# Wide attentions: where the context rows are put in the order of the value products

### What does this kernel compute?

```python
q = layernorm(x) @ Wq
k, v = ctx @ Wk, ctx @ Wv
p = softmax(q @ k.T * dim_head ** -0.5, over the keys, masked)
x = x + tanh(gate) * ((p @ v) @ Wo + b)
```

### Which lines change?

POOL's function `spread` goes. SP issues four transfers from SBUF to SBUF for each unit instead: for `ch` and for `cl` one with the blocks 0 and 1 of each tile and one with block 0 again. Each counts 16 on a semaphore of the unit's parity, and TensorE waits for 64 more of it before the unit's first value product. SP issues them for the first two units when their low parts are there, and for each later unit when the last value product of the unit two before it is done. Before POOL writes `ch` and `cl` anew, it waits for the transfers that read them.

```diff
@@ -479,7 +479,7 @@
 
     norm = Norm(c, pre + "ln", hn, bias_row, twice=null)
     sem = lambda n: c.sem(pre + n)
-    mask_in, cs_in, spread_ready = sem("mask_in"), sem("cs_in"), sem("spread")
+    mask_in, cs_in, spread_in = sem("mask_in"), sem("cs_in"), [sem(f"spread{u}") for u in range(2)]
     w_high, w_low = sem("w_high"), sem("w_low")
     ht_full, ht_out, hq_high, hq_low, high, low = (sem(n) for n in ("ht_full", "ht_out", "hq_high", "hq_low", "high", "low"))
     v_full, v_done, k_full, k_done, q_full, q_done = (sem(n) for n in ("v_full", "v_done", "k_full", "k_done", "q_full", "q_done"))
@@ -535,12 +535,26 @@
             if boot:
                 boot.sync_second(sp)
 
+            def spread(un):
+
+                for src, dst in ((ch, vh), (cl, vl)):
+                    rows = src[un.u][0:DC, :].bitcast(FP).rearrange("c (t b k) -> c t b k", b=2, k=S)
+                    copies = dst[un.u][0:DC, :, :, :].bitcast(FP)
+                    sp.dma_start(copies[:, :, 0:2, :], rows).then_inc(spread_in[un.u], 16)
+                    sp.dma_start(copies[:, :, 2, :], rows[:, :, 0, :]).then_inc(spread_in[un.u], 16)
+
+            for un in (first, second):
+                sp.wait_ge(low, un.k + 1)
+                spread(un)
+
             def body(it, last):
                 for u in range(2):
                     un = Unit(it, u, passes)
+                    sp.wait_ge(low, un.k + 3)
                     if not (u == 1 and isinstance(it, int) and it == units // 2 - 2):
-                        sp.wait_ge(low, un.k + 3)
                         load(cs, cs_in, un.next().next().next())
+                    sp.wait_ge(v_full, un.k * 4 + 4)
+                    spread(un.next().next())
 
             n = units // 2
             body(0, False)
@@ -558,6 +572,7 @@
             def split(un, raw=cs):
                 if raw is cs:
                     pool.wait_ge(cs_in, (un.k - 1) * 16)
+                    pool.wait_ge(spread_in[un.u], un.it * 64)
                 G.tensor_tensor(ch[un.u][0:DC, :], raw[0:DC, :], c.zero[0:DC, 0:GT], ALU.add).then_inc(high, 1)
                 pool.wait_ge(high, un.k + 1)
                 G.tensor_tensor(cl[un.u][0:DC, :], raw[0:DC, :], ch[un.u][0:DC, :].bitcast(FP), ALU.subtract).then_inc(low, 1)
@@ -566,15 +581,6 @@
 
                 pool.wait_ge(hq_high, g + 1)
                 G.tensor_tensor(hl[i], hT, hh[i].bitcast(FP), ALU.subtract).then_inc(hq_low, 1)
-
-            def spread(un, part):
-
-                pool.wait_ge((high, low)[part], un.k + 1)
-                src, dst = ((ch, vh), (cl, vl))[part]
-                st = src[un.u][0:DC, :].bitcast(FP).rearrange("c (t b k) -> c t b k", b=2, k=S)
-                zero = c.zero[0:DC, :].rearrange("c (t b k) -> c t b k", b=2, k=S)
-                G.tensor_tensor(dst[un.u][0:DC, :, 0:2, :], st, zero, ALU.add)
-                G.tensor_tensor(dst[un.u][0:DC, :, 2, :], st[:, :, 0, :], zero[:, :, 0, :], ALU.add).then_inc(spread_ready, 1)
 
             def scale_probs(n, un, t):
 
@@ -600,16 +606,13 @@
                 boot.pool_first(pool)
             if boot:
                 norm.rstd(pool, 0)
-            spread(first, 0)
             split_rows(0, 0)
             norm.rstd(pool, 1)
-            spread(first, 1)
             if null:
                 norm.rstd(pool, 1, 1)
             else:
                 split_rows(1, 1)
             scale_probs(0, first, 0)
-            spread(second, 0)
 
             def body(it, last):
                 for u in range(2):
@@ -636,16 +639,11 @@
                             split(un.next().next())
                         if t == 0 and not null and not prior and u == 0:
                             norm.rstd(pool, 2)
-                        if t == 1 and not end:
-                            spread(un.next(), 1)
                         if null and prior and u == 1:
                             if t == 2:
                                 add(it - 1)
                             if t == 3:
                                 add_rows(it - 1)
-                        if t == 3 and not last:
-                            pool.wait_ge(v_full, n + 1)
-                            spread(un.next().next(), 0)
                         if t == 2 and not null and not prior and u == 0:
                             if boot:
                                 pool.wait_ge(boot.rows_ready, 1)
@@ -682,7 +680,7 @@
             def value_job(un, t, out):
 
                 if t == 0:
-                    te.wait_ge(spread_ready, un.k * 2 + 2)
+                    te.wait_ge(spread_in[un.u], un.it * 64 + 64)
                 for e in range(2):
                     at = (un.p * 2 + e) * NJ * DH
                     lhs = [v[un.u][0:VR, t, e:e + 2, :].rearrange("c b k -> c (b k)") for v in (vh, vl)]
```

### Where does the old version spend its time?

One profiled execution on the slowest core, in us unless ns is written; L12 is line 12 of the kernel. 1 busy time (PEld: TensorE's weight loads), 2 busy tenths in 40 slices (PEclk: granted clock), 3 DMA queues, 4 the chain that ended last, 5 costly groups with the idle time before them and its releaser, 6 DMA issues. The chain is left out here.

```text
span 3080.6 us, 89544 instructions
## 1 busy us (share of the span) xinstructions
PE 2901.3 (94%) x34642; PEld 2264.9 (74%) x34642; DVE 2225.0 (72%) x5778; ACT 1579.8 (51%) x2906; POOL 1182.4 (38%) x1274
## 2 busy tenths in 40 slices
PE   7999799999998999859997999999998999999978
PEld 6888545555546888746666888888886888888864
DVE  6777666666655666568887777788766788878766
ACT  6777311211113777537774333333336777777756
POOL 6677200000003777564450000000004677777753
PEclk9999899999999999979998999999998999999989
DMA  5000166666661000011111333323330000000001
GB/s 157 20 10 8 62 187 178 182 181 179 184 169 35 12 10 10 2 52 27 25 26 57 111 105 104 105 97 96 106 112 16 12 10 9 9 10 10 10 1 55
DMA packets 110872, 211.98 MB, mean 69 GB/s; under 512 B 18738, under 2 KB 30450, under 8 KB 110195
## 3 DMA queue, kind: packets, MB, share of 16 engines
q1 hardware_dynamic: 110194, 208.98, 22.8%
q10 hardware_dynamic: 512, 0.92, 0.1%
HBM read 198.29 MB, written 5.77 MB: 66 GB/s over the span
## 5 line engine op out<-in xcount | busy, mean ns | idle before, releaser
L384 PE MATMUL ps<-parts 128*128 128x512 f32 (+3 forms) x1568 | 623.3, 398 | 34.1 <-DVE parts L1002 18.2
L385 PE MATMUL ps<-parts 128*128 128x512 f32 (+3 forms) x1568 | 565.1, 360 | 0.0
L386 PE MATMUL ps<-parts 128*128 128x512 f32 (+3 forms) x1568 | 563.7, 359 | 0.0
L318 POOL TENSOR_TENSOR rstd<-mv,eps 128x4 f32<-128x4 f32 x106 | 21.2, 200 | 998.4 <-DVE mv L301 998.2
L1941 ACT ACTIVATE work<-ps 128x512 f32<-128x512 f32 x272 | 162.5, 598 | 441.9 <-PE ps L386 441.7
L384 PEld LDWEIGHTS ps<-parts 128*128 128x128 f32 (+2 forms) x1568 | 299.4, 191 | 106.3 <-ACT work L837 26.4
L582 POOL TENSOR_TENSOR work<-work 128x512 f32<-128x512 f32 x256 | 266.9, 1043 | 278.1 <-DVE work L972 278.1
L386 PEld LDWEIGHTS ps<-parts 128*128 128x128 f32 (+2 forms) x1568 | 298.8, 191 | 46.0
L385 PEld LDWEIGHTS ps<-parts 128*128 128x128 f32 (+2 forms) x1568 | 301.2, 192 | 20.6
L1906 PEld LDWEIGHTS ps<-early,work 128*128 128x128 f32 x2176 | 281.5, 191 | 18.8 <-DVE pause L1995 0.3
L1906 PE MATMUL ps<-early,work 128*128 128x128 f32 x2176 | 288.0, 275 | 0.1
(11 more groups left out here) (296 smaller groups left out, 6072.6 us busy)
## 6 DMA issues: line engine op xcount, KB each, us to landing
work<-gate_rows SPq DMA_DIRECT2D x128, 512.0 KB, 5.7
work<-expert_rows SPq DMA_DIRECT2D x512, 128.0 KB, 2.9
work<-gate_rows SPq DMA_DIRECT2D x128, 256.0 KB, 7.0
work<-in_ctxT SPq DMA_DIRECT2D x72, 192.0 KB, 2.4
out<-x SPq DMA_DIRECT2D x16, 256.0 KB, 2.3
work<-work SPq DMA_DIRECT2D x224, 16.0 KB
work<-work SPq DMA_DIRECT2D x16, 128.0 KB, 2.3
early<-in_l0f_w SPq DMA_DIRECT2D x1, 1536.0 KB
```

Source lines behind the costliest of these rows:

```text
L384: T.matmul(out, lh, rh, start=True, stop=False)
L385: T.matmul(out, lh, rl, start=False, stop=False)
L386: return T.matmul(out, ll, rh, start=False, stop=True)
```

### What were the times without the change?

| | before |
|---|---|
| time, median of 3 runs | 3075.03 us (3073.38 to 3079.5) |
| profiled execution, its own time | 3082.58 us |
| its span | 3080.6 us |
| PE busy | 2901.3 us (94%) |
| DVE busy | 2225.0 us (72%) |
| ACT busy | 1579.8 us (51%) |
| POOL busy | 1182.4 us (38%) |
| DMA packets, data | 110872, 211.98 MB |

### What happened to the run time?

Run time went up by 0.61%.

| | before | after |
|---|---|---|
| time, median | 3075.03 us (3073.38 to 3079.5, 5 runs) | 3096.09 us (3090.32 to 3098.17, 5 runs) |
| ratio, 95% interval | | 1.0061 (1.005 to 1.0073) |
| profiled execution, its own time | 3082.58 us | 3097.16 us |
| its span | 3080.6 us | 3095.2 us |
| POOL busy | 1182.4 us | 932.2 us |

The change makes the kernel slower by 0.6%, about 19 us by the ratio. POOL has 250 us less work. The profiled execution of the kernel before was one of its longer ones, so the two spans differ by 14.6 us only.

What follows compares the result with a forecast made beforehand. The prediction took TensorE to bound the wide attentions; 3075 us plus 10 us for the late first value product minus 3 us from a shorter POOL queue and less disturbed DVE gave 3082 us, range 3073 to 3092 us.

Steps and rivals of the forecast that it cites:

- TensorE bounds the steady state: Steady stretches of layers 0 and 6: TensorE busy 279.9 of 285 and 577.8 of 580 us, so nearly all POOL savings are off-path.
- The new transfers have a whole unit's time: Steady state: transfers have near 19 us before their values are wanted, so they add nothing.
- The first value product is late by 9 to 12 us: Start of layer 0: four transfers queue behind the last x load, land at 30 to 33 us; 10 us taken.
- Only that start costs anything: Whole kernel: 10 us lost at layer 0's start, no delay at starts of layers 2 and 6; sum 3082 us.
- A shorter POOL queue and a less disturbed DVE give back 3 us: POOL's queue, and DVE at the starts of the stages: may give back 0 to 5 us, 3 taken.
- The way to the other side: Strongest counter-case: first transfers not held up by loads, probabilities earlier everywhere, 5 us gain, 3070 us; no separate chance given.

### Why the time came out so, and where the prediction missed

The main cause of the slowdown is SP's order of issue in layer 0, not the moving of the data. It acts in two places. First, the first unit's four transfers stood in one queue behind the last load of x, and TensorE waited 9.9 us for them; with that load issued behind the transfers the ratio to the kernel before fell from 1.0061 to 1.0023, and the kernel took 3084.06 us beside 3077.15. Second, SP's new wait for a value product held back 30 weight loads (by 19 us, from 57.65 to 76.83 us) and the load of a later unit's context behind them. That stopped POOL for 7.9 us and TensorE for 4.1 us. With these loads at the end of the layer as well, the ratio was 0.9995 (0.9985 to 1.0004), 3075.81 us beside 3076.14. By the ratios the first is worth 0.38% (12 us) and the second, with the first out of the way, 0.28% (9 us). The place of the loads matters by itself: with the first cured and the loads moved ahead of SP's wait instead, TensorE waited 5.2 us for a later unit's transfers, now behind the loads, and the ratio was 1.0014.

I forecast 3082 us, in a range from 3073 to 3092; it took 3096.09 us. Point by point:

- *TensorE bounds the steady state, so 255 us less of POOL bring nearly nothing there.* Right. The same matmuls of layer 6 took 582.8 us before and 582.7 us after, those of layer 2 264.8 and 264.7 us, while POOL's work in 580 us of layer 6 fell from 411 to 297 us.
- *The new transfers have a whole unit's time, so they add nothing in the steady state.* Right while SP is free to issue them, and the starts of layers 2 and 6 show no wait for a transfer either. Where 30 loads stood ahead of them in SP's stream, one unit's transfers were 5.2 us late all the same.
- *The first value product is late by 9 to 12 us, since its transfers queue behind the load of x.* Right in the cause and nearly in the size: the load lands at about 26.8 us, the first value product starts at 29.37 us with 9.9 us of idle time before it, and 11.7 us were lost in that stretch. The price of the pieces was too high: I took 74 ns of an engine for each, 7 us for the four transfers. In the packet records of that stretch those of 256 B take about 23 ns and those of 512 B about 44 ns, so 768 of each over 16 engines are (768 x 23 + 768 x 44) / 16 = 3.2 us. TensorE also was ready 1.6 us sooner, so part of the agreement is luck. And the step has a part that I did not have: SP was held for 12.90 us in issuing the first of the four and could issue the others only from 22.53 us. How much of the delay is SP's and how much the queue's, no run separates. The Trainium skill (DMA: Bandwidth & Descriptors, "Two DMAs through the same engine are not ordered") says that the descriptors of one queue of one DMA engine start in order, though they may finish out of it. The trace fits this, with pieces wanted at 19.5 us that moved only from 24.7 us on, when the load was nearly through; it does not test it, as SP's issue ended only at 22.5 us.
- *Only that start costs anything; the sum is 3075 + 10 - 3 = 3082 us.* This is the step that failed. The diff shows that the wait on the last value product stands in SP's first two units, ahead of the 30 weight loads, and SP's row of the loads (57.65 us to about 88.6 us) was there to be read. I asked when each transfer would be wanted, but not what else SP issues behind the new wait, so a second stall was put at nothing. It cost 6.6 us in the stretch where POOL splits a later unit's context (4.1 us of idle time and the rest at the lower clock). With that term the sum would have been 3089 us. Of what was still missing, the first stall measured 11.7 us where I took 10, and the gain of 3 us does not show in the measured time: 3075 + 11.7 + 6.6 is 3093 us, and 3075 us times the ratio of 1.0061 is 3094.
- *A shorter POOL queue and a less disturbed DVE give back 3 us.* The traces have such gains in layer 0, in all five kernels without the copies: 1.5 and 1.0 us at two places where TensorE had waited 0.8 us for POOL, so that the term was of the right kind there and 2.5 us in size. Another 1.6 us before the first scores come with an earlier rise of TensorE's pace, whose cause is open. Elsewhere there is next to nothing: at the start of layer 2 the kernel after is 0.7 us faster over one stretch (30.3 to 29.6 us over the same matmuls) and slower by as much just ahead of it. The measured time shows no gain: with both stalls removed, the interval of the ratio is 0.9985 to 1.0004, which holds 1 and does not exclude 3 us.
- *The way to the other side, at 3070 us: the transfers aren't held up, and an earlier POOL helps everywhere by 5 us.* With nothing held up (the load of x behind the transfers, the weight loads last) the kernel took 3075.81 us, and 5 us of gain lie outside the interval. The first half of it can be had; an earlier POOL helps in layer 0 and not in the steady work.

What remains open is the clock. A stretch of 6.8 us at half clock (1.2 GHz for 2.4) begins in or just behind an idle time in five of the six kernels: in the kernel after (from 115.1 us), in the kernel before (from 76.5 us), with only the load of x moved (from 102.2 us), with only the weight loads moved, ahead of SP's wait (from 83.7 us), and with both of these (from 89.4 us). The kernel without either stall, the weight loads last, has none between 30 and 320 us. The idle times are 1.9 to 5.2 us long; yet 1.9 us of idle time at 87 us in the kernel after brought none. That makes the cost of a stall larger than its idle time, but which stall brings one was not isolated, and the time of the kernel with the weight loads moved alone (3093.97 us, the same ratio of 1.0061 as with nothing moved) stays partly unexplained for that reason.

### What carries over to other kernels?

When work moves from a compute engine to transfers, read the whole stream of the issuing engine, not only the transfers: a wait put into it delays every load behind it, and a long row of loads delays every transfer behind it. Where the first transfers share a queue with the loads of the inputs, as here, what is wanted first must be issued first, and loads that nobody wants soon go to the end. And 250 us of work taken off an engine brought next to nothing, because TensorE bounds the steady work: the gain to expect is that of the few waits that end on that engine or on one that it slows, here 2.5 us.

### What did the runs show of the hardware beyond that?

- DVE's scalings of 128x128 tiles (`tensor_scalar`) ran slower while POOL's copies ran. Timeline of the kernel before, DVE and POOL:

```profile
8.33 1.26 POOL L576 TENSOR_TENSOR parts<-parts,zero 96x512 fp32r<-96x512 f32 x1
8.39 2.50 DVE L310 TENSOR_SCALAR hn<-x,mv,rstd 128x128 f32<-128x128 f32 x4 [0.31 <-POOL rstd L320]
...
39.67 3.75 DVE L241 TENSOR_SCALAR rows<-rows,tg 128x128 f32<-128x128 f32 x6
40.79 1.27 POOL L576 TENSOR_TENSOR parts<-parts,zero 96x512 fp32r<-96x512 f32 x1
42.02 0.73 POOL L577 TENSOR_TENSOR parts<-parts,zero 96x256 fp32r<-96x256 f32 x1
43.35 0.67 DVE L970 TENSOR_REDUCE work<-work 128x8 f32<-128x512 f32 x1
```

  and of the kernel after, where POOL has no copies to do:

```profile
8.40 1.11 DVE L310 TENSOR_SCALAR hn<-x,mv,rstd 128x128 f32<-128x128 f32 x4 [0.31 <-POOL rstd L320]
...
49.98 2.22 DVE L241 TENSOR_SCALAR rows<-rows,tg 128x128 f32<-128x128 f32 x6
```

  The same four instructions took 2.50 us beside the copies and 1.11 us without them, and six others 3.75 and 2.22 us. The second delay reached TensorE: the reduction behind it (L970), then POOL's scaling, then TensorE's wait of 0.76 us at 45.44 us. It goes on in the steady work of layer 6, where the 56 instructions of L310 that work on `hn` fall from 514 to 339 ns each in 580 us; DVE has 10 us less work there, and TensorE is no faster for it. The Trainium skill (SBUF — State Buffer, "Who interferes with whom") states that VectorE and GpSimd share one pair of ports, that `tensor_scalar` can use it, and that the one that comes second is fully blocked; the rows fit this, though no run here varied it alone.

- The 1.6 us by which the first scores came sooner are a matter of TensorE's pace, not of this delay. Timeline of TensorE, the kernel before and then the kernel after:

```profile
17.98 0.63 PE L385 MATMUL ps<-parts 128*128 128x512 f32 x1
18.69 0.40 PE L384 MATMUL ps<-parts 128*128 128x512 f32 x1
```
```profile
12.22 0.63 PE L385 MATMUL ps<-parts 96*128 96x512 f32 x1
12.92 0.40 PE L384 MATMUL ps<-parts 96*128 96x512 f32 x1
```

  A 512-column matmul of the first microseconds takes 0.63 us, as in later stretches whose granted clock is 0.50, and then 0.40 us. The change came at 18.4 us in the kernel before and between 12 and 14.5 us in the five without the copies, while the transposes that had waited for DVE came only 0.1 us sooner (10.93 for 11.04 us). Why the pace rose sooner is open.

- An issue can hold SP far longer than its usual 0.63 us: 12.90 us for the transfer behind the x load. With the load of x behind the first unit's transfers the first transfer's issue took 1.77 us, and that of the second unit, now the one behind the load, 8.86 us. The engine that issues waits with its queue, and whatever it should issue next waits with it.
